# One spread matmul for both channel halves of a Mamba scan, with VectorE's product reading it twice

## The diff under test

Where a step is spread, TensorE now writes B into bank 0 of the pair only. VectorE's product reads this bank for both halves (a broadcast operand), and its output, and du, run over the halves in reverse order: half 1 is written first, half 0, on top of B, last. The order within a half is the same.

```diff
-                for h in range(HALVES):
-                    last = nc.tensor.matmul(X[s % 2][:, h, :], sel[:, n, :], parts[:, u % 2, :], start=True, stop=True)
+                last = nc.tensor.matmul(X[s % 2][:, 0, :], sel[:, n, :], parts[:, u % 2, :], start=True, stop=True)
             last.then_inc(sem("m_b"), 1)
...
-                        nc.vector.tensor_tensor(X[s % 2], du[u % 2], X[s % 2], ALU.mult).then_inc(sem("m_dbu"), 1)
+
+                        spread = X[s % 2][:, 0:1, :].broadcast_to([P, HALVES, UT])
+                        nc.vector.tensor_tensor(X[s % 2][:, ::-1, :], du[u % 2][:, ::-1, :], spread,
+                                                ALU.mult).then_inc(sem("m_dbu"), 1)
```

## The computation

```python
xz = x @ in_proj_w.T
xi, z = jnp.split(xz, 2, axis=-1)
xp = jnp.pad(xi, ((0, 0), (D_CONV - 1, 0), (0, 0)))
xc = _silu(conv_b + sum((xp[:, k:k + l, :] * conv_w[:, k] for k in range(D_CONV))))
dbl = xc @ x_proj_w.T
dt = jax.nn.softplus(dbl[..., :DT_RANK] @ dt_proj_w.T + dt_proj_b)
Bm = dbl[..., DT_RANK:DT_RANK + D_STATE]
Cm = dbl[..., DT_RANK + D_STATE:]
dA = jnp.exp(dt[..., None] * A)
dBu = (dt * xc)[..., None] * Bm[:, :, None, :]
# scan over time, for every channel d and state n:
#   h = dA_t * h + dBu_t ;  y_t = sum over n of h * C_t
```

## Baseline

| | before |
|---|---|
| time, median of 3 | 1322.75 us |
| profiled execution | 1322.54 us |
| its span | 1320.7 us |
| TensorE matmuls (PE) | 996.8 us busy, 75% |
| TensorE weight loads (PEld) | 754.4 us busy, 57% |
| VectorE (DVE) | 1058.5 us busy, 80% |
| ScalarE (ACT) | 865.6 us busy, 66% |
| GpSimd (POOL) | 944.3 us busy, 71% |
| scan, L1303 | 256 x 2279 ns |
| product for spread steps, L1298 | 65 x 1215 ns and 64 x 1215 ns |
| spread matmul, L620 | 258 x 388 ns |

### One profiled run, no edit

The page is one execution under the profiler, slowest core; times in us unless marked ns, Lnnn a source line. Parts: engine busy times, 40 slices in busy tenths (PEclk is TensorE's granted clock), DMA queues, the critical chain, the costliest instruction groups (busy, mean ns, idle before and its releaser), DMA issues.

```text
span 1320.7 us, 17176 instructions
## 1 busy us (share of the span) xinstructions
PE 996.8 (75%) x6058; PEld 754.4 (57%) x6058; DVE 1058.5 (80%) x1420; ACT 865.6 (66%) x1504; POOL 944.3 (71%) x509
## 2 busy tenths in 40 slices
PE   5789889899899899898898887635364454987472
PEld 2466666666766766776676665634352233666362
DVE  6599999998999999999998999988028998565611
ACT  3799998998998998998998987241223233332130
POOL 3399899898998998998898997957443232334633
PEclk9899999999999999999999988755586866987576
DMA  5224433323422322322322224131121000000115
GB/s 150 73 89 115 127 91 103 129 82 111 122 88 78 93 87 78 94 85 79 95 82 82 88 86 133 39 128 37 61 82 41 0 0 0 1 1 17 41 57 143
DMA packets 76566, 101.92 MB, mean 77 GB/s; under 512 B 7256, under 2 KB 40920, under 8 KB 76096
## 3 DMA queue, kind: packets, MB, share of 16 engines
q1 hardware_dynamic: 73408, 94.46, 23.6%
q0 software_dynamic: 3072, 6.36, 1.4%
HBM read 85.49 MB, written 15.30 MB: 76 GB/s over the span
## 4 chain that ended last, share of the span: by engine, by line
DVE 35%; PE 30%; issue 16%; POOL 9%; ACT 8%; DMA 2%; POOLq 0%; SPq 0%; DVEq 0%; ACTq 0%
DVE r L1303 12%; DVE PS L1298 7%; PE PS L673 4%; PE PS L637 4%; PE PS L614 4%; POOL dispatched L403 3%; DVE rows_out L552 3%; PE PS L683 2%; DVE stats L535 2%; PE PS L393 2%; ACT wo L799 2%; POOL wi L970 2%; PE PS L687 2%; DVE work L1384 2%; PE PS L382 2%
## 5 line engine op out<-in xcount | busy, mean ns | idle before, releaser
L970 POOL TENSOR_TENSOR wi<-r,work 128x1024 f32<-128x1024 f32 x256 | 602.5, 2368 | 85.5 <-DVE r L1303 80.5
L1303 DVE TENSOR_TENSOR_SCAN r<-wo,PS 128x1024 f32<-128x1024 f32 x256 | 576.4, 2279 | 24.9 <-PE PS L614 20.4
L637 PEld LDWEIGHTS PS<-ident,wi 128*128 128x128 f32 x2048 | 238.8, 143 | 81.6 <-issue 68.9
L637 PE MATMUL PS<-ident,wi 128*128 128x128 f32 x2048 | 272.2, 277 | 3.8 <-POOL wi L970 3.8
L815 ACT ACTIVATE work<-work,bT 128x256 f32<-128x256 f32 x508 | 215.3, 496 | 0.2
L799 ACT ACTIVATE wo<-work,acols 128x510 f32<-128x510 f32 x256 | 168.3, 710 | 9.3 <-DVE r L1303 6.9
L614 PE MATMUL PS<-ident,work 128*128 128x128 f32 x1016 | 139.9, 283 | 38.3 <-DVE r L1303 38.3
L799 ACT ACTIVATE wo<-x,acols 128x510 f32<-128x510 f32 x256 | 167.4, 710 | 1.9 <-DVE x L1285 1.3
L614 PEld LDWEIGHTS PS<-ident,work 128*128 128x128 f32 x1016 | 117.8, 145 | 48.0 <-DVE r L1303 47.4
L673 PE MATMUL PS<-xT,w_misc 128*128 128x512 f32 x256 | 121.7, 601 | 1.7 <-ACT xT L572 1.7
L546 POOL TENSOR_TENSOR rstd<-var,minus_half 128x8 f32<-128x8 f32 (+1 forms) x24 | 54.7, 2281 | 95.2 <-DVE var L541 95.2
(11 more groups left out here) (191 smaller groups left out, 1716.2 us busy)
## 6 DMA issues: line engine op xcount, KB each, us to landing
work<-c_rows SPq DMA_DIRECT2D x256, 256.0 KB, 3.2
x<-x_in SPq DMA_DIRECT2D x8, 512.0 KB, 5.8
combined<-slots SPq DMA_DIRECT2D x4, 1024.0 KB, 6.0
r<-combined SPq DMA_DIRECT2D x8, 512.0 KB, 6.1
dispatched<-slots SPq DMA_DIRECT2D x2, 1040.0 KB, 7.2
work<-dispatched SPq DMA_DIRECT2D x8, 260.0 KB, 3.5
wi<-wi_in SPq DMA_DIRECT2D x1, 2048.0 KB, 8.6
wo<-wo_in SPq DMA_DIRECT2D x1, 2048.0 KB, 13.1
```

The source lines that it names most:

```text
L637: last = nc.tensor.matmul(y4[:, i, h, :], hC[:, s % RING, UT * h + P * i:UT * h + P * i + P], ident[:], start=False, stop=(n == STATE - 1 ...
L970: nc.gpsimd.tensor_tensor(halves_of(hC[:, s % RING]), halves_of(hs[:, s % RING]), Cs[:, s % C_RING, :].rearrange("p (h t) -> p h t", h=1). ...
L1303: nc.vector.tensor_tensor_scan(hs[:, s % RING, way], dA[:, s % RING, way], flat(X[s % 2])[:, way], 0.0, ALU.mult, ALU.add).then_inc(sem("m ...
```

## Timing with the edit

The kernel now needs 0.6% less time.

The kernel with the change takes 1312.95 us (median of 8 executions, 1312.02 to 1316.67) against 1322.38 us for the kernel before in the same comparison (8 executions, 1318.47 to 1323.95): 9.4 us less, ratio 0.994, interval 0.9924 to 0.9956. The profiled execution of the change took 1316.67 us, so it is the slowest of the eight; its span is 1314.8 us, 5.9 us less than that of before. What its trace shows is therefore not all of the 9.4 us.

A forecast was written before the change was run, and what follows sets the result against it. Four engines nearly level in the scan phase, VectorE fullest, TensorE setting the pace in each unit's crowded stretch. About 2.5 x 0.22 us in 16 units, 9 us, cut to 8 us, gave 1315 us, range 1305 to 1324.

The forecast's parts named there:

- Place: Scan phase: TensorE's crowded stretch holds steps 2 and 4, sometimes 7; steps 7, 8, 9, 13, 15 mostly run behind VectorE.
- The term: Spread inputs in TensorE's stretch: about 2.5 x 0.22 us in each of 16 units, 9 us, slightly less, 8 us.
- Cost of the product: VectorE's product at spread steps: reading one bank twice and writing halves in reverse costs nothing, still 1.21 us.
- The slower side of the forecast: VectorE's product 0.1 us slower on each of 129, 13 us, less 8 us gained: 1328 us; slower by over 0.2%: 0.13.
- The step that failed: Spread steps 7, 8, 9, 13 and 15, mostly behind VectorE: their saving only makes TensorE wait longer.
- The size: Whole kernel: 8 us gained, giving 1315 us; chance of faster by over 0.2%: 0.72, within 0.2%: 0.15.

## Review

### Why the prediction was right, and which of its steps were off

**The main cause.** The scan phase works in 16 units of 16 steps, and in about half of the steps TensorE makes the input by the spread matmul that the change halves. The change is faster because, once per unit, TensorE sets the pace of all engines in a stretch of some 20 us crowded with convolution, projection and diagonal matmuls, and two inputs of that stretch, those of steps 2 and 7, stand on the critical path; each held it up for 0.43 us and now for 0.22 us. With the single matmul at those two steps alone, 32 of the 129 matmuls gone that the whole change takes out, the kernel took 1315.89 us against 1323.41 us, 7.5 us faster; by the path it is about 2 x 0.21 x 16 units = 6.7 us (a little less, as in three units hardly anything was won at step 2). With it at 2, 4, 7, 8 and 9 it took 1313.09 us against 1323.30 us, not surely more than that: in the two traces TensorE's last transposes back start at 847.6 and 847.8 us.

**Place.** The forecast took TensorE's crowded stretch as the place where time is won and most other spread steps as behind VectorE. That held. It counted steps 2 and 4, and sometimes 7, and kept 8 us for them. The steps were 2 and 7: the input of step 4 is followed by the wait for ScalarE's copy of Y out of PSUM, so its saving only lengthens that wait. TensorE's idle time ahead of the diagonal matmuls that wait for the copy rose from 9.4 to 12.7 us over 14 units, 0.24 us each, about the matmul taken out; with steps 2 and 7 alone it stayed at 9.3 us, and with steps 2, 4, 7, 8 and 9 it was 12.2 us. The input of step 7 stands right ahead of the transposes back, for which VectorE waits: these waits fell from 9.2 to 6.2 us over 14 times, and the way from the diagonal matmuls to the transposes back from 9.09 to 8.88 us in each unit. It was on the path every time and not only sometimes. The term was thus 6.7 us instead of 8.

**Cost of the product.** That reading one bank twice and writing the halves in reverse order costs nothing held: with the pair kept and only the product changed the kernel took 1323.03 us against 1323.41 us, with products of 1208 to 1214 ns. The slower side of the forecast, a slower product, did not come.

**The step that failed** is that in steps 13 and 15, as in 7, 8 and 9, the saving would only make TensorE wait longer. For 7 that was the wrong side of the path, as said. For the steps at a unit's end the longer wait is not free. With the single matmul only at steps 13, 15 and 0 the kernel took 1332.02 us against 1323.30 us, 8.7 us slower, although TensorE had less to do: it idled 0.91 and 2.18 us ahead of a unit's start instead of 0.70 and 1.96 us, its granted clock was 0.51 to 0.53 (near 1.2 of 2.4 GHz) over the first 7 us of four units, every second one, whose starts had 1.00, 1.00, 1.00 and 0.76 before, and the twelve matmuls there, which begin the crowded stretch and lie on the path, took 1.97 + 3.62 us where they had taken 1.09 + 1.88 us. Up to the diagonal matmuls these four units lost 9.8 us together. The units in between had a short stretch of half clock already in the kernel before. That the matmuls taken out bring the half clock is seen where the units come at the same moment: with the single matmul at all steps but 2 and 7 a burst begins at 347.94 us and in the kernel before at 347.91 us, with the same clock until then; it ran at 0.52 over its first 7 us behind 2.17 us of idle time, and at 1.00 behind 1.97 us in the kernel before. A slower side was therefore real, by a mechanism that the forecast had not considered.

The Trainium skill, page "TensorE: Matmul & The Clock Gate", section "HAM oscillation — how this bites in real kernels", tells of a matmul kernel in which TensorE's waits for a DMA between bursts let the clock fall, so that each burst begins at the low clock. The rows just named agree that a burst behind a wait can begin at half clock (0.51 to 0.53); the waits here are for VectorE, and 2.18 us of idle time were enough, with 0.91 us shortly before.

**The size.** 1312.95 us lies 2 us below the forecast 1315 us, and part of that nearness is luck. The traces take the rest apart. Each row is one traced execution, in us: its time; the bursts, TensorE's work from its restart at a unit's start to the diagonal matmuls, added up over the thirteen that begin between 140 and 760 us; TensorE's first to its last transpose back, nearly the whole scan phase; and the span behind that.

| single matmul at steps | time | thirteen bursts | scan phase | behind it |
|---|---|---|---|---|
| none (before) | 1322.54 | 160.2 | 735.1 | 467.5 |
| none, but the new product | 1320.94 | 160.3 | 735.3 | 465.6 |
| all (the change) | 1316.67 | 157.3 | 728.6 | 468.0 |
| all, compared again | 1319.33 | 160.7 | 732.0 | 467.7 |
| 2 and 7 | 1312.18 | 156.2 | 728.4 | 462.6 |
| 2, 4, 7, 8 and 9 | 1317.72 | 156.2 | 728.4 | 468.3 |
| all but 2 and 7 | 1329.68 | 171.4 | 745.5 | 464.4 |
| 13, 15 and 0 | 1334.43 | 171.1 | 745.0 | 468.1 |

The scan phase of the change is 6.5 us shorter in its first trace, about what the two inputs give; what the clock takes from some bursts there it gives back to others. In the second trace of the same code the half clock stands at the starts of two units that had the full clock in the first (0.58 and 0.57 over 8 us, against 1.00 and 1.00), in one of them the twelve matmuls take 5.32 us instead of 2.81 us, and the scan phase is 3.1 us shorter than before; that comparison gave 1319.41 us against 1323.41 us, 4.0 us faster. Behind the scan phase, where the code is the same in all, the span differs by up to 5.7 us from trace to trace. The executions near 1312 us would fit the short one of the trace with steps 2 and 7 (an estimate: 1316.67 less 468.0 - 462.6 is 1311.3 us); but no execution of the change near 1312 us was traced, so the rest of the 9.4 us is not attributed. The sure part of the gain is the 6.7 us on the path, and in the second trace the clock took about half of it away.

**What stays open.** Steps 13, 15 and 0 cost 8.7 us alone but little or nothing within the whole change: it took 1312.95 us in one comparison and 1319.41 us in another, while the kernel with steps 2, 4, 7, 8 and 9 took 1313.09 us, on a different chip. The parts do not add up. One reason is seen: the idle time before a burst does not decide its clock alone. In the two traces of the change TensorE idled 2.32 us before a burst that began at 693.99 us in one, at full clock, and at 693.53 us in the other, at half. How the moment at which the units come decides it was not worked out. Nor was it parted whether it is the longer idle time or the smaller number of matmuls ahead of it that lowers the clock, which of steps 13, 15 and 0 does the harm, and whether the kinds of matmul in the stretch ahead matter.

### What to carry to other kernels

Where four engines are level, ask for each place of a repeated instruction whether it stands on the chain: two of eight places in each unit carried this gain, and an idle stretch right behind a place (here the wait for a copy) swallows what is saved there. Work that is taken from TensorE while another engine sets the pace is not free of risk: it becomes idle time, the granted clock can fall at the next burst, and if that burst is on the path the kernel gets slower by doing less. Before a gain of half a per cent is believed, look at the granted clock at the starts of the bursts in more than one trace, and keep the old form where TensorE idles anyway.

### What the runs showed of the hardware

- Less TensorE work made the kernel slower: with 48 matmuls of 96x512 fewer, those of steps 13, 15 and 0, it took 8.7 us more. The granted clock from 90 to 745 us was 0.96 against 0.98, and TensorE was busy for longer, 1000.6 us against 996.8 us.
- Idle time of 1.97 us before a burst of matmuls went with full clock in the kernel before, and 2.17 us at the same moment with half clock where all steps but 2 and 7 were changed; but 2.32 us went with full clock in one trace of the change and with half clock in the other.
- The same code on the same inputs has levels of its own: ten executions of the change lay between 1311.95 and 1320.36 us. Not all of the spread is in the scan phase. Two kernels, with steps 2 and 7 and with steps 2, 4, 7, 8 and 9 changed, reach nearly the same point of the scan phase (the last scans there end within 0.5 us of one another), and their traced executions take 1312.18 and 1317.72 us. The 5 us arise in the stages behind it, whose code is the same in both. From 1040 to 1130 us TensorE is busy 49.63 us and does 221 matmuls with steps 2 and 7 changed, at a granted clock of 0.77; with steps 2, 4, 7, 8 and 9 it is busy 49.64 us and does 198, at 0.72. From 1130 to 1200 us it is busy 61.46 us and 61.45 us, with 391 matmuls at 0.93 and 369 at 0.90. Why the clock differs there is not shown.
- VectorE reading one PSUM bank for both halves and writing two in reverse order took 1208 to 1214 ns for 1024 elements a partition, as the plain form in place did.
